# Row chunks of 112, 128, 128 and 80 rows for the projection's stores, and other orders of the key and query transfers

### What does this kernel compute?

```python
def _L0_gnn_ref(X, A, W_in, W_out):              # layer 0
    return norm_rows(A) @ X @ W_in + norm_rows(A.T) @ X @ W_out
...
def _L1_gnn_ref(x, spatial_encoding, edge_encoding, Wq, Wk, Wv, Wo):
    n, d = x.shape                               # 3327, 128
    h = Wq.shape[0] // d                         # 8
    q = (x @ Wq.T).reshape(d, n, h)              # 128 heads
    k = (x @ Wk.T).reshape(d, n, h)
    v = (x @ Wv.T).reshape(d, n, h)
    a = jnp.einsum('dnh,dmh->dnm', q, k) * d ** (-0.5)
    a = a + spatial_encoding + edge_encoding     # adj twice
    a = jax.nn.softmax(a, axis=2)
    out = jnp.einsum('dnm,dmh->dnh', a, v).reshape(n, h * d)
    return out @ Wo.T
...
h = jnp.maximum(_layernorm(x), 0.0); x = x + _L0_gnn_ref(h, adj, W_in, W_out)
h = jnp.maximum(_layernorm(x), 0.0); x = x + _L1_gnn_ref(h, adj, adj, Wq, Wk, Wv, Wo)
```

### What does the change do?

The row chunks get boundaries that are multiples of 16 rows: 112, 128, 128 and 80 instead of 127, 128, 128 and 65; the first row of a chunk moves with them. The third and fourth gathers at the end have 81 and 80 rows instead of 80 and 81. A head's keys are read with each source row repeated three times on neighbouring partitions, instead of the 24 rows three times over; the queries' scratch tensor has its parts innermost, so that row order on the partitions matches, and the queries come in one transfer instead of three. `attend_by_rows`, whose loads change in the same way,, is skipped at run time unless a range test fails.

```diff
@@ -47,7 +47,8 @@
 LOCAL = ROWS + 1
 LC = -(-LOCAL // P)
 LP = LC * P
-R = -(-ROWS // 16) * 16
+ROW_STEP = 16
+R = -(-ROWS // ROW_STEP) * ROW_STEP
 TOK = R * P
 OUT_TOK = (OUT_ROWS + 1) * P
 VW = H + 1
@@ -70,7 +71,7 @@
 SCORE_LEAD = 10
 PRODUCT_EARLY, PRODUCT_LATE = 3.5, 1.5
 NEG = -1e30
-CUTS = (0, 128, 256, 336, OUT_ROWS + 1)
+CUTS = (0, 128, 256, 337, OUT_ROWS + 1)
 JOIN_AFTER = 3
 EARLY_OUT = CUTS[-2] - 1
 LIMIT = 30.0
@@ -241,17 +242,25 @@
 PRODUCT_LOADS, SUM_LOADS = 16 * KINDS.count("p"), 16 * KINDS.count("s")
 
 
+def load_keys(sp, kp_d, d, k_all, width, done):
+
+    sp.dma_start(k_all[0:PARTS * PARTS * H, 0:width], bass.AP(kp_d, d * N, [[TOK, PARTS * H], [0, PARTS], [1, width]])).then_inc(done, 16)
+
+
+def load_queries(sp, qp_d, d, first, q, width, done):
+
+    sp.dma_start(q[0:PARTS * PARTS * H, 0:width],
+                 bass.AP(qp_d, d * N + first, [[0, PARTS], [TOK, PARTS * H], [1, width]])).then_inc(done, 16)
+
+
 def load_head(sp, qp_d, kp_d, v_d, b, d, w, q, k_all, v, done):
 
-    rows = PARTS * H
-    sp.dma_start(k_all[0:PARTS * rows, :], bass.AP(kp_d, d * N, [[0, PARTS], [TOK, rows], [1, NP]])).then_inc(done, 16)
-    for part in range(PARTS):
-        sp.dma_start(q[part * rows:(part + 1) * rows, 0:w],
-                     bass.AP(qp_d, part * H * TOK + d * N + b * NB, [[0, PARTS], [TOK, H], [1, w]])).then_inc(done, 16)
+    load_keys(sp, kp_d, d, k_all, NP, done)
+    load_queries(sp, qp_d, d, b * NB, q, w, done)
     sp.dma_start(v[:].rearrange("p j w -> p (j w)"), bass.AP(v_d, d * (N * VW), [[C * VW, P], [1, C * VW]])).then_inc(done, 16)
 
 
-HEAD_LOADS = 16 * (2 + PARTS)
+HEAD_LOADS = 16 * 3
 
 
 def finish_and_project(nc, w, qp_d, kp_d, v_d, o_d, keep):
@@ -263,7 +272,13 @@
         centred, h2, squares2 = s.sb("centred", [P, LC, F]), s.sb("h2", [P, LC, F]), s.sb("squares2", [P, LC, F])
         h_t = s.sb("h_t", [P, LP])
         degree, stats = s.sb("degree", [P, 5, 2 * LC]), s.sb("stats", [P, 4, LC])
-        parts = [[s.sb(f"parts{kind}{b}", [P, PARTS, H, P], BF16) for b in range(2)] for kind in "qk"]
+        parts = [[s.sb(f"parts{kind}{b}", [P, PARTS * H, P], BF16) for b in range(2)] for kind in "qk"]
+
+        def part(kind, c, a):
+
+            rows = parts[kind][c % 2][0:rows_of[c]]
+            return rows.rearrange("p (a h) t -> p a h t", h=H)[:, a] if kind else rows.rearrange("p (h a) t -> p h a t", a=PARTS)[:, :, a]
+
         rest, squares = [[s.sb(f"{n}{kind}", [P, W]) for kind in "qk"] for n in ("rest", "squares")]
         sums = [s.sb(f"sums{kind}", [P, P]) for kind in "qk"]
         norm_top, core_top = s.sb("norm_top", [P, 2, LC]), s.sb("core_top", [P, 2])
@@ -294,8 +309,9 @@
         block = ctx.enter_context(nc.Block())
         ident, x1 = keep["ident"], keep["x1"]
 
-        row0 = [max(P * c - 1, 0) for c in range(LC)]
-        rows_of = [min(P * (c + 1) - 1, R) - row0[c] for c in range(LC)]
+        row0 = [max(P * c - ROW_STEP, 0) for c in range(LC)]
+        rows_of = [min(P * (c + 1) - ROW_STEP, R) - row0[c] for c in range(LC)]
+        assert all(n % ROW_STEP == 0 for n in rows_of)
         groups = ((0, 1), (1, LC))
         factor = (SCALE, 1.0)
 
@@ -325,7 +341,7 @@
                     n = rows_of[c]
                     sp.wait_ge(part3[kind], c + 1)
                     sp.dma_start(bass.AP(dst, row0[c] * P, [[P, n], [TOK, PARTS * H], [1, P]]),
-                                 parts[kind][c % 2][0:n].rearrange("p a h t -> p (a h) t")).then_inc(parts_stored[kind][c % 2], 16)
+                                 parts[kind][c % 2][0:n]).then_inc(parts_stored[kind][c % 2], 16)
             for c in range(LC):
                 n = rows_of[c]
                 for half in range(2):
@@ -352,7 +368,7 @@
                 n = rows_of[c]
                 for kind in range(2):
                     pool.wait_ge(part2[kind], c + 1)
-                    pool.tensor_tensor(parts[kind][c % 2][0:n, 2], by_head(rest[kind], n), parts[kind][c % 2][0:n, 1],
+                    pool.tensor_tensor(part(kind, c, 2), by_head(rest[kind], n), part(kind, c, 1),
                                        ALU.subtract).then_inc(part3[kind], 1)
 
         @block.tensor
@@ -433,12 +449,12 @@
                     if c >= 2:
                         act.wait_ge(parts_stored[kind][c % 2], 16 * (c // 2))
                     act.wait_ge(product[kind], c + 1)
-                    act.activation(parts[kind][c % 2][0:n, 0], by_head(py[kind], n), ACT.Copy, scale=factor[kind])
+                    act.activation(part(kind, c, 0), by_head(py[kind], n), ACT.Copy, scale=factor[kind])
                     if c:
                         act.wait_ge(summed[kind], c)
                     act.activation(squares[kind][0:n], py[kind][0:n], ACT.Square).then_inc(squared[kind], 1)
                     act.wait_ge(rest_left[kind], c + 1)
-                    act.activation(parts[kind][c % 2][0:n, 1], by_head(rest[kind], n), ACT.Copy).then_inc(part2[kind], 1)
+                    act.activation(part(kind, c, 1), by_head(rest[kind], n), ACT.Copy).then_inc(part2[kind], 1)
 
             act.wait_ge(ones_set, LC)
             for c in range(LC):
@@ -503,7 +519,7 @@
                     if c:
                         dve.wait_ge(part3[kind], c)
                     dve.scalar_tensor_tensor(out=by_head(rest[kind], n), in0=by_head(py[kind], n), scalar=factor[kind],
-                                             in1=parts[kind][c % 2][0:n, 0], op0=ALU.mult, op1=ALU.subtract).then_inc(rest_left[kind], 1)
+                                             in1=part(kind, c, 0), op0=ALU.mult, op1=ALU.subtract).then_inc(rest_left[kind], 1)
                     if c:
                         dve.wait_ge(topped[kind], c)
                     dve.tensor_reduce(sums[kind][0:n], squares[kind][0:n].rearrange("p (h t) -> p t h", h=H), AX_X, ALU.add).then_inc(summed[kind], 1)
...
 def graph_layers(nc, x, x_local, a_in, a_out, mix_w, adj_t, adj, w, wo, out):
-    qp_d = nc.dram_tensor("q_parts_scratch", (PARTS, H, TOK), BF16)
+    qp_d = nc.dram_tensor("q_parts_scratch", (H, PARTS, TOK), BF16)
     kp_d = nc.dram_tensor("k_parts_scratch", (PARTS, H, TOK), BF16)
```

More of the change, by code:

```diff
@@ L1008, in _ @@
                     if r0 == 0:
-                        sp.dma_start(k_all[0:PARTS * rows, 0:N], bass.AP(kp_d, d * N, [[0, PARTS], [TOK, rows], [1, N]])).then_inc(head_loaded, 16)
+                        load_keys(sp, kp_d, d, k_all, N, head_loaded)
                         sp.dma_start(v[:].rearrange("p k w -> p (k w)"), bass.AP(v_d, d * N * VW, [[0, P], [1, N * VW]])).then_inc(head_loaded, 16)
-                    for a in range(PARTS):
-                        sp.dma_start(q[a * rows:(a + 1) * rows, 0:n],
-                                     bass.AP(qp_d, a * H * TOK + d * N + r0, [[0, PARTS], [TOK, H], [1, n]])).then_inc(rows_loaded, 16)
+                    load_queries(sp, qp_d, d, r0, q, n, rows_loaded)
                     sp.dma_start(a_rows[0:n, :], adj[r0:r0 + n, :]).then_inc(rows_loaded, 16)
@@ L1026, in _ @@
                     pe.wait_ge(head_loaded, 32 * heads)
-                    pe.wait_ge(rows_loaded, 16 * (PARTS + 1) * (i + 1))
+                    pe.wait_ge(rows_loaded, 16 * 2 * (i + 1))
                     for a, b in col_pieces(N):
```

### What does the profiler show before the change?

How to read it: one execution, slowest core, us unless ns; L and a number is a source line. 1 busy time by engine, 2 the same in 40 slices (tenths; PEclk the granted TensorE clock), 3 DMA queues, 4 the chain that set the end, 5 groups by cost and what they waited for, 6 DMA issues and landing times. The chain is left out here.

```text
span 1575.3 us, 49206 instructions; the slowest of 8 cores (1564.0 to 1575.3 us)
## 1 busy us (share of the span) xinstructions
PE 1371.7 (87%) x20981; PEld 796.0 (51%) x20981; DVE 1311.7 (83%) x1433; ACT 1311.3 (83%) x1039; POOL 1075.9 (68%) x549
## 2 busy tenths in 40 slices
PE   6761138999899999999999999999999999997975
PEld 2330014655565556556555555566555655663534
DVE  7850128999899999999999999999989998997853
ACT  4130128999899999999999999999999999995950
POOL 4120106887788788878887888788878887886790
PEclk9785578999999999999999999999999999998986
DMA  9720324443344434443444344334433443233421
GB/s 289 224 69 18 80 87 131 120 121 109 85 120 120 117 87 121 121 116 87 121 123 114 88 125 127 109 92 124 121 107 96 120 120 109 76 83 96 126 69 44
DMA packets 98314, 173.76 MB, mean 110 GB/s; under 512 B 32383, under 2 KB 69667, under 8 KB 97323
## 3 DMA queue, kind: packets, MB, share of 16 engines
q1 hardware_dynamic: 98091, 170.55, 38.4%
HBM read 155.03 MB, written 15.47 MB: 108 GB/s over the span
## 5 line engine op out<-in xcount | busy, mean ns | idle before, releaser
L812 ACT ACTIVATE at_sum<-at_sum 128x2496 f32<-128x2496 f32 (+1 forms) x387 | 883.8, 2284 | 0.3 <-DVE at_sum L773 0.3
L712 PE MATMUL at_score<-heads_q,heads_k 128*32 128x416 bf16 (+1 forms) x13416 | 803.0, 343 | 64.3 <-DMA heads_v<-v_scratch 43.9
L712 PEld LDWEIGHTS at_score<-heads_q,heads_k 128*32 128x32 bf16 x13416 | 524.5, 142 | 484.7 <-issue 227.5
L735 PE MATMUL at_acc<-at_sum,heads_v 128*9 128x416 f32 (+1 forms) x4644 | 682.5, 514 | 11.1 <-ACT at_sum L812 10.6
L685 POOL TENSOR_TENSOR at_single<-at_single,heads_adj 128x832 f32<-128x832 f32 (+1 forms) x260 | 507.6, 1972 | 164.2 <-ACT at_single L807 164.0
L773 DVE SCALAR_TENSOR_TENSOR at_sum<-heads_adj,at_score 128x832 f32<-128x832 f32 (+1 forms) x585 | 558.6, 1008 | 47.0 <-PE at_score L712 40.8
L685 POOL TENSOR_TENSOR at_single<-at_single,at_adj 128x832 f32<-128x832 f32 x256 | 505.6, 1994 | 121.7 <-ACT at_single L807 121.6
L773 DVE SCALAR_TENSOR_TENSOR at_sum<-at_adj,at_score 128x832 f32<-128x832 f32 x576 | 554.6, 1018 | 40.5 <-PE at_score L712 33.6
L807 ACT ACTIVATE at_single<-at_score 128x832 f32<-128x832 f32 x516 | 432.9, 861 | 36.1 <-PE at_score L712 35.6
L735 PE MATMUL at_acc<-at_single,heads_v 128*9 128x416 f32 (+2 forms) x2580 | 409.9, 445 | 0.0
L735 PEld LDWEIGHTS at_acc<-at_sum,heads_v 128*9 128x9 f32 x4644 | 158.9, 91 | 76.3 <-ACT at_sum L812 48.9
(11 more groups left out here) (105 smaller groups left out, 320.5 us busy)
## 6 DMA issues: line engine op xcount, KB each, us to landing
heads_k<-k_parts_scratch SPq DMA_DIRECT2D x129, 468.0 KB
heads_adj<-adj_t SPq DMA_DIRECT2D x52, 416.0 KB, 8.8
at_adj<-adj_t SPq DMA_DIRECT2D x52, 416.0 KB, 8.7
heads_v<-v_scratch SPq DMA_DIRECT2D x129, 117.0 KB
heads_q<-q_parts_scratch SPq DMA_DIRECT2D x384, 19.5 KB
attended_scratch<-at_o SPq DMA_DIRECT2D x448, 14.6 KB
pr_w<-w SPq DMA_DIRECT2D x6, 512.0 KB, 8.9
ag_a<-a_in SPq DMA_DIRECT2D x2, 1329.0 KB, 22.7
```

The costliest lines, as they stand in the source:

```text
L712: last = pe.matmul(score[n % SCORES][row:row + STRIP, parity, 0:w], keys[:, PAIR * plan.pair[step] + parity, row:row + STRIP], q[t % KQV][ ...
L735: last = pe.matmul(acc[t % 2][row:row + VW, a:a + w // cuts], v[t % KQV][:, PAIR * plan.pair[n % S] + parity, :], slot(n)[:, parity, a:a + ...
L812: act.activation(tile, tile, ACT.Exp).then_inc(exped, 1)
```

### How long did it take before?

| | before |
|---|---|
| time, median of 3 (lowest to highest) | 1573.39 us (1572.67 to 1574.55) |
| the profiled execution: its time, the span of its slowest core | 1577.07 us, 1575.3 us |
| busy share of the span: PE, DVE, ACT, POOL | 87%, 83%, 83%, 68% |
| the 4th and 5th of 40 slices (118 to 197 us): PE busy tenths, DMA GB/s | 1 and 1, 18 and 80 |
| head loads: keys, queries, values | x129 of 468 KB, x384 of 19.5 KB, x129 of 117 KB |

### Faster or slower?

Change in run time: -6.5%.

| | before | after |
|---|---|---|
| time | 1573.18 us (1572.67 to 1574.55) | 1471.5 us (1470.80 and 1472.11) |
| ratio, with its 95% interval | | 0.9352 (0.933 to 0.9375) |
| span of the slowest core in the profiled execution | 1575.3 us | 1469.0 us |
| cores' spans | 1564.0 to 1575.3 us | 1459.2 to 1469.0 us |

What follows compares the result with a forecast made beforehand. The prediction took the projection, where the change acts, to be bound by its scratch stores, not by an engine. Its terms, 72.6 + 18 + 2 + 4 = 97 us off 1573.4, gave 1477 us, range 1466 to 1492.

Steps and rivals of the forecast that it cites:

- main step: Projection: scratch stores of 127 rows go through one DMA engine, 128, 112 and 80 rows spread; both ScalarE waits vanish, 72.6 us.
- the last gather: End of the chain: 80 rows instead of 81, spread over 16 engines instead of 9, 10.36 us to 5.8; counted 4 us less.
- the attention: Attention: ScalarE is busy almost without a break and head loads run three turns ahead, so nothing expected there.
- Its rival, that only multiples of 16 are spread: Projection stores, 120/72-row experiment: all but multiples of 16 run on one engine, waits return, over 1540 us; no chance given.
- One reading of the prediction: Sync queue, projection: the keys' 127-row store took the queue 38.19 us, a 128-row chunk's 3.24 us, read as one engine against 16.
- The two store waits: Projection: ScalarE's waits of 33.86 us for the queries' and 38.78 us for the keys' chunk 0 store vanish, 72.6 us.
- The value store ahead of the first head load: Before the attention: first head load waits only for value chunk 1's store, going out about 211 instead of 229.27, 18 us off.
- The first head's keys: First head load: keys read by 24 source rows instead of 3 repeats outermost may land some 2 us sooner.
- The other side: Attention: innermost key repeats slow 129 head loads, 0.8 us wait per turn gives back 103 us, near 1580; slower 0.03, same 0.01.

### Why was the prediction right?

It forecast 1477 us, 97 us less than before; measured are 1471.5 us, 102 us less. Its main step, the stores of 127 rows, carries nine tenths of the gain and held. Two steps missed: the last gather gained a fifth to a third of what was forecast, and the attention, put at nothing, gained some 5 us.

**The main cause: the projection's stores of 127 rows ran on one DMA engine.** In the two stretches in which ScalarE waited for a store, the 16 DMA engines were busy 0.08 of the time and moved 18 GB/s. A store of 127 rows is 127 x 24 = 3048 runs of 256 bytes; the two of chunk 0 ended 43 us apart (ScalarE was freed at 143.05 and 186.12 us), so a run took about 14 ns. With 112, 128, 128 and 80 rows the share in that stage is 0.70 at 174 GB/s, each store lands in 4.2 to 5.8 us, and no one waits for it. With the old row counts put back into the changed kernel it took 1566.6 us, with waits of 34.0 and 38.8 us against 33.9 and 38.8 before; with the new row counts alone in the kernel before, it took 1477.3 to 1483.5 us, a ratio of 0.9414 where the whole change gives 0.9352. The prediction took the count of 127, a prime, as the cause. Its rival, that only multiples of 16 are spread, falls: chunks of 120 and 72 rows, neither a multiple of 16, had no store wait. Nor does any odd count do it: in the kernel before, the keys of the 65-row chunk (390 KB) were stored from 202.2 us on, with nothing beside them but the value store of 127 rows, and up to 206.0 us the share was 0.47 at 112 GB/s. Where a chunk begins was not varied apart from its count, but chunks of 128 rows that begin at rows 127 and 255 were spread too, with a share of 0.86 at 216 GB/s from 186 to 196 us.

One reading of the prediction was off. It put the 38.19 us that the keys' store of chunk 0 took the queue beside 3.24 us for a chunk of 128 rows, as a matter of their own counts. In the sync engine's queue (SPq) of the kernel before, with start and duration in us, the issue behind it has 128 rows and took longer:

```profile
98.76 0.24 SPq L327 DMA_DIRECT2D q_parts_scratch<-pr_partsq  x1
102.94 38.19 SPq L327 DMA_DIRECT2D k_parts_scratch<-pr_partsk  x1
141.18 42.95 SPq L327 DMA_DIRECT2D q_parts_scratch<-pr_partsq  x1
```

Each long issue ends 2 us ahead of the moment at which ScalarE is freed by the store in front of it, so it is that store which holds the queue up.

The Trainium skill, "DMA: Bandwidth & Descriptors", section "Why a DMA increments its semaphore by 16 and not by 1", says that a transfer gets the largest number of engines up to 16 that divides the outermost counts of both its sides, and names 127 partitions as a case of one. By that rule 112, 128 and 80 rows give 16 engines and 120 gives 15. The traces agree as far as they can show it, with busy shares of 0.08, 0.70 and 0.73.

**The two store waits, 72.6 us: held, slightly low.** The stretch of the query and key chunks shrank from 101.8 to 27.7 us, by 74.1. Of the 1.5 us above the waits, 1.1 are a wait of ScalarE for TensorE at the keys of the last chunk, which the changed kernel doesn't have:

```profile
195.66 1.02 ACT L436 ACTIVATE pr_partsk<-pr_psum 65x1024 bf16<-65x1024 f32 x1 [1.09 <-PE pr_psum L384]
```

It goes with TensorE's clock, granted at 0.55 of full speed from 186 to 196 us there and at 1.00 in the changed kernel's matching stretch (116 to 124 us). Over the whole of the old stretch it was 0.62, most of the time at the lower of its two levels as the engine stood idle behind the stores, over the new one 0.98, and the same 53 matmuls took 22.9 us instead of 27.9.

**The value store ahead of the first head load, 18 us: held, slightly low.** The value store of chunk 0 goes out 2.8 us after ScalarE's first value copy begins, before and after. The head load followed it by 26.7 us and now by 6.5, which is 20.2 us less. The prediction let the load go out 8.4 us after the first value store, held up by the second store's issue alone. That assumption was off in both parts: the two issues with the wait between them were over 5.3 us after the first began, and then the queue waited another 1.2 us for the store of chunk 0, which landed 6.4 us after its issue.

**The first head's keys, some 2 us: low by half.** From the issue of the first head load to the first score matmul 11.0 us passed before and 6.9 us now, 4.1 us less. With the row chunks alone it was 11.5 us, at a DMA busy share of 0.47 instead of 0.78, and with the old row chunks and the new loads 6.5 us, so the gain is that of the new loads and not of the stores. The cores bear it out: 10.5 to 11.7 us on all 16 of the two kernels with the old loads, 6.2 to 8.3 on all 32 of the four with the new. Nor is it the single query transfer, since with three query transfers the kernel took 1471.13 us and the span from keys to score was 7.0 us. What the kernels with the gain share is the order of the keys, 24 source rows outermost instead of 3 repeats; the keys are 468 KB of a head's 643.5 KB. The keys' order alone, with the queries' loads of before, was not tried. The Trainium skill, "DMA: Bandwidth & Descriptors", section "Rules for kernel authors", says that a leading broadcast of c copies confines a transfer to at most c engines. The shares of 0.47 and 0.78 agree in direction; they include the value loads and stores, so the count of 3 can't be read from them.

**The last gather, 4 us: this step failed.** Its time was taken to scale with the engines, from 9 for 81 rows to 16 for 80, but it went from 10.36 to 9.62 us only. The busy time by stretch shows why, for the 10 us of the gather before

```profile
1534.20:1544.60 10.40, 9.56 (x35) 7.63 (x36) 4.11 (x9) 2.76 (x3) 0.00 (x0) 0.57 0.51 145
```

and after

```profile
1429.50:1439.10 9.60, 8.42 (x39) 6.96 (x40) 4.12 (x9) 2.66 (x3) 0.00 (x0) 0.82 0.82 155
```

The busy share rose from 0.51 to 0.82, so the engines did take part, but the rate stood almost still, at 145 and 155 GB/s: 36 runs of 512 bytes a row, at 10.40 x 16 x 0.51 / 2916 = 29 ns of engine time each before and 9.60 x 16 x 0.82 / 2880 = 44 ns after. (The share counts whatever else moved in that time, so these are estimates.) More engines took part, and each took longer for a run; what bounded the rate, no run here tells. The row count does set the share: with 80 rows and the old row chunks it was 0.81, with 81 rows and the new ones 0.52. The time follows only a little. With 81 rows the gather took 10.2 to 11.9 us on the 16 cores of two kernels, 10.8 on average, with 80 rows 9.1 to 10.2 us on the 32 cores of four, 9.4 on average. So the cut is worth some 1.4 us on an average core and 0.7 between the two slowest, not 4.

**The attention, nothing: this step failed too, by some 5 us.** The prediction expected nothing because ScalarE is busy almost without a break and the head loads run three turns ahead. But in the kernel before the loads often landed late all the same. TensorE's weight loads (PEld), which open the scores of a turn, waited for them from 243 to 1500 us (waited for, us in total, times, longest):

```profile
PEld at_score L712 <- DMA heads_v<-v_scratch: 41.1, 77, 5.5
```

All transfers of a head count up one semaphore, so the transfer named is only the last of them. In the changed kernel there is no such wait from 144 to 1400 us. What it cost shows in ScalarE's largest operation (L812, L828 after), which runs three times a turn. From its 5th to its 351st start, that is from turn 2 to turn 117 of 129, it took on the 8 cores of each profiled execution:

| kernel | loads | us, lowest to highest core |
|---|---|---|
| before | old | 1124.7 to 1129.2 |
| new row chunks alone | old | 1124.0 to 1128.5 |
| changed | new | 1121.0 to 1121.6 |
| changed, old row chunks | new | 1121.0 to 1121.8 |
| changed, 120, 128, 128 and 72 rows | new | 1121.0 to 1121.8 |
| changed, queries in three transfers | new | 1121.0 to 1121.5 |

No core with the old loads is as fast as the slowest with the new, whatever the row chunks, and the means of the kernel before and the changed one differ by 5.6 us. As with the first head, what the four faster kernels share is the order of the keys; that order alone was not tried. On the two slowest cores the whole attention took 1294.0 and 1288.7 us, 5.3 less. The last 12 turns are another matter: they took 131.7 to 141.3 us on the cores before and 129.2 to 139.3 after, and where that scatter comes from is open.

**How the sum came out.** In the spans, 106.3 us were saved: the store waits, the value store, the keys and the attention gave 1.5, 2.2, 2.1 and 5.3 us more than forecast, the gather 3.3 less, and 2 us lie outside these steps. In the times 101.7 us were saved, as the profiled execution of before was 4 us above its median. So part of the nearness of 97 to 102 is luck: the gather's surplus stood in for gains that were left out.

**The other side didn't come.** The prediction's way to a time that is not faster was that the keys' repeats innermost slow every head load. They did not: ScalarE's waits for scores in the attention are 27.2 us over 8 places, 35.6 us over 13 before.

### What carries over to other kernels?

Look for stretches in which an engine waits for a transfer while the DMA busy share is near one sixteenth: the transfer is probably on one engine, and its outermost count is the first suspect. Here a chunk of 127 rows cost some 94 us in three stores (the stretches that held them shrank by 74.1 and 20.2 us), and moving 15 rows into the last chunk removed that at no cost that the trace shows. A broadcast belongs on an inner dimension, and more engines help only as long as nothing else bounds the rate: read GB/s beside the busy share before counting on them. And loads that are issued turns ahead are not for that reason on time: before a term is put at nothing, look whether anything waits for them.

### What did the runs show of the hardware that was not expected?

- One slow transfer holds up the queue's later issues, not only its own waiters. Behind the 127-row queries' store (issued in 0.24 us) the issue of the keys' took 38.19 us and that of the next chunk's queries, which has 128 rows, took 42.95 us. In the changed kernel the same three took 0.33, 0.30 and 0.39 us.
- Head loads issued three turns ahead were still waited for in 77 places, with the keys' 3 repeats outermost (243 to 1500 us), and in none with their 24 source rows outermost and the new query loads (144 to 1400 us).
- The same gather of 1.4 MB in 512-byte runs ran at 145 to 155 GB/s whether the DMA engines were busy 0.51 or 0.82 of the time, while the stretch of the first head's loads, with long runs of keys and value stores beside them, reached 232 GB/s at 0.78.
